# Sparse attention tower: the own key is excluded before the subtraction, and scores are copied before the drop

**Profiler page.** One profiled execution on the slowest core, in us unless ns is written; L12 is line 12 of the kernel. 1 busy time (PEld: TensorE's weight loads), 2 busy tenths in 40 slices (PEclk: granted clock), 3 DMA queues, 4 the chain that ended last, 5 costly groups with the idle time before them and its releaser, 6 DMA issues.

```text
span 2548.6 us, 47052 instructions
## 1 busy us (share of the span) xinstructions
PE 1986.8 (78%) x11274; PEld 1233.3 (48%) x11274; DVE 2315.3 (91%) x8692; ACT 1752.7 (69%) x3557; POOL 1927.9 (76%) x3018
## 2 busy tenths in 40 slices
PE   4773757778788888888888878887878888888885
PEld 2221325555555555555555555554555555555553
DVE  4663969999999999999999999999999999999993
ACT  2442437777777777777777777777777777877774
POOL 6631437888888888888888787888887888888883
PEclk8886969999999999999999999999999999999997
DMA  1000100000000000000000000000000000000000
GB/s 36 15 4 14 20 5 3 3 11 3 13 2 12 2 12 2 12 2 10 2 12 2 8 6 2 12 2 12 2 12 2 12 2 12 2 12 2 11 1 13
DMA packets 35760, 20.89 MB, mean 8 GB/s; under 512 B 21461, under 2 KB 32347, under 8 KB 35707
## 3 DMA queue, kind: packets, MB, share of 16 engines
q1 hardware_dynamic: 32118, 17.44, 2.9%
q0 software_dynamic: 2048, 2.10, 0.4%
q10 hardware_dynamic: 1541, 0.75, 0.1%
HBM read 13.91 MB, written 2.10 MB: 6 GB/s over the span
## 4 chain that ended last, share of the span: by engine, by line
DVE 62%; issue 11%; POOL 8%; ACT 2%; PE 2%; DVEq 1%; POOLq 0%; ACTq 0%
DVE c_largest L1570 17%; DVE c_left L1568 15%; DVE c_left_lesser L1560 7%; DVE c_greater L1531 7%; DVE c_greater L1558 6%; DVE c_greater L1562 6%; DVE c_largest L1572 6%; POOL c_masked L1492 2%; POOL c_lesser L1411 2%; POOL c_scores L1397 1%; POOL c_shift L1485 1%; POOL c_rstd L1462 1%; PE c_ps_s L1072 1%; POOL c_h L1449 0%; POOL c_both L1403 0%
## 5 line engine op out<-in xcount | busy, mean ns | idle before, releaser
L1091 PE MATMUL c_ps_o<-c_expT,c_vals 128*33 128x128 f32 x5120 | 663.4, 277 | 343.6 <-ACT c_expT L1275 341.3
L1091 PEld LDWEIGHTS c_ps_o<-c_expT,c_vals 128*33 128x33 f32 x5120 | 523.3, 112 | 586.7 <-ACT c_expT L1275 568.0
L1492 POOL TENSOR_TENSOR c_masked<-c_scores,c_masked 128x516 f32<-128x516 f32 x512 | 655.1, 1280 | 105.5 <-ACT c_masked L1265 99.1
L1265 ACT ACTIVATE c_masked<-c_scores,c_shift 128x516 f32<-128x516 f32 x512 | 371.2, 725 | 414.2 <-POOL c_shift L1485 411.2
L1072 PE MATMUL c_ps_s<-c_kT,c_qT 128*128 128x512 f32 x1024 | 549.0, 619 | 13.5 <-ACT c_kT L1237 13.5
L1568 DVE MATCH_REPLACE8 c_left<-c_largest,c_left 128x274 f32<-128x274 f32 x1024 | 434.3, 424 | 0.0
L1570 DVE MAX8 c_largest<-c_left 128x8 f32<-128x274 f32 x1024 | 433.5, 423 | 0.0
L1411 POOL TENSOR_TENSOR c_lesser<-c_both,c_greater 128x258 int32<-128x258 int32 x512 | 374.9, 732 | 54.1 <-DVE c_greater L1531 2.4
L1270 ACT ACTIVATE c_masked<-c_masked,c_shift 128x516 f32<-128x516 f32 x512 | 370.6, 724 | 59.9 <-POOL c_masked L1492 57.9
L1403 POOL TENSOR_TENSOR c_both<-c_scores 128x258 int32<-128x258 int32 x512 | 343.5, 671 | 42.6
L1275 ACT ACTIVATE c_expT<-c_ps_t 128x640 f32<-128x640 f32 x512 | 356.7, 697 | 12.2 <-PE c_ps_t L1081 11.7
(11 more groups left out here) (189 smaller groups left out, 2618.9 us busy)
## 6 DMA issues: line engine op xcount, KB each, us to landing
c_w_routed<-in_w_routed SPq DMA_DIRECT2D x64, 129.0 KB, 2.0
c_x_in<-normedT SPq DMA_DIRECT2D x32, 128.0 KB, 2.3
c_vals<-mem_v SPq DMA_DIRECT2D x128, 0.5 KB
out<-c_result SPq DMA_DIRECT2D x16, 128.0 KB, 2.0
e_w<-in_w_b SPq DMA_DIRECT2D x32, 32.5 KB, 1.8
hidden<-in_table,token_ids POOLq DMA_INDIRECT x64, 2.5
e_w<-in_L_ffn_W SPq DMA_DIRECT2D x32, 32.0 KB, 2.0
e_b<-in_b SPq DMA_DIRECT2D x32, 0.2 KB, 2.2
```

The costliest lines, as they stand in the source:

```text
L1091: last = nc.tensor.matmul(ps_o[0:HV, j * P:(j + 1) * P], vals[u][:, c, :], expT[j % 2][:, c, :], start=(c == 0), stop=(c == T))
L1265: nc.scalar.activation(masked[j % 2][:, :], scores[u][:, j, :], ACT.Relu, scale=-STEEP, bias=shift[:, j, 1:2]).then_inc(dropped, 1)
L1492: nc.gpsimd.tensor_tensor(masked[j % 2][:, :], scores[u][:, j, :], masked[j % 2][:, :], ALU.subtract) \
```

**Old kernel.**

| What | us |
|---|---|
| profiled execution | 2550.34 |
| its span | 2548.6 |
| VectorE busy in the span | 2315.3 (91%) |
| GpSimd busy in the span | 1927.9 (76%) |
| ScalarE busy in the span | 1752.7 (69%) |
| VectorE busy in 1200 to 1464 us (two batches, 16 heads) | 258.54 of 264 |
| ScalarE there, copies of queries and keys (L1234, L1237) | 9.3 + 2.4 |
| ScalarE there, feed-forward steps and the attended rows' copy | 24.1 |

**Task.**

```python
scores = einsum('bhnd,bhsd->bhns', q, k) * hd ** -0.5 * scale   # 512 queries x 516 keys
scores = where(diag, neg, scores)                # the own key is excluded
vk = top_k(scores, 32)[0][..., -1:]              # the 32nd largest of each row
scores = where(scores < vk, neg, scores)         # the others are dropped
out = einsum('bhns,bhsd->bhnd', softmax(scores), v)
```

**Change tried.** ScalarE's list now has the copy of the next head's score tile in front of the drop of the present tile. GpSimd's list has the exclusion of the own key in the next head's tile in front of its wait for the drop and the subtraction; the addition of the halves stays behind the subtraction. No operation is added or taken away.

```diff
@@ ScalarE, head
                 for j in range(T):
-                    drop(n, u, j)
                     if not last:
                         copy_scores(b, hh + 1, j)
+                    drop(n, u, j)
                     if j == 1 and not first:
                         copy_outputs(n - 1)
@@ GpSimd, head
                         take_greater(n + 1, j - 1)
+                    if not last:
+                        exclude_self(b, hh + 1, j)
                     pool.wait_ge(dropped, n * T + j + 1)
                     nc.gpsimd.tensor_tensor(masked[j % 2][:, :], scores[u][:, j, :], masked[j % 2][:, :], ALU.subtract) \
                         .then_inc(subtracted, 1)
                     if not last:
-                        exclude_self(b, hh + 1, j)
                         add_halves(n + 1, 1 - u, j)
```

**Predicted.** VectorE was taken to bound the attention stage at 16.5 us per head; after the change, serial tiles of 16.5 plus 1.2 side work make 17.7, so 128 heads lose 154 us: 2705 us, range 2590 to 2800.

**Effect.** The edit cost 5.2% of the run time.

The kernel became slower: 2683.06 us, median of 4 runs (2677.62 to 2690.64), against 2551.57 us (4 runs, 2551.04 to 2552.72) before. The ratio is 1.0517, with a 95% interval from 1.0489 to 1.0545. The difference is 131.5 us. The profiled execution took 2685.64 us, its span is 2683.9 us.

The account below looks back on a forecast made before the run.

Parts of the forecast that it names:

- A tile takes 3.4 us in series, the first 5.3 and the second 4.4.: ScalarE and GpSimd, per tile: copy, drop, subtraction, exponent in series take 3.4 us; waits for score matmuls make 5.3 and 4.4.
- the forecast 16.5: Changed kernel, one head: four tiles of 5.3, 4.4, 3.4 and 3.4 us sum to 16.5 us, without ScalarE's side work.
- Side work adds 1.2 us, so a head takes 17.7.: ScalarE's side work, 2.2 us per head, partly hides behind the score matmul; 1.2 counted, giving 17.7 us per head.
- the base: Attention stage before the change: VectorE's pace of 16.5 us per head, read from two batches of 16 heads.
- The 48.6 us in which VectorE waits for exclusions should largely go.: VectorE's pairing: 1.28 us of subtraction leaves the front of the exclusion; losing the 48.6 us wait alone gives about 2505 us.
- VectorE waiting again in the end: VectorE's pairing: with heads at 17.7 us, VectorE waits for exclusions again; no size given for this wait.
- The wait of 411 us in front of the drop was not room.: ScalarE's 411 us wait for shifts looks like room for a 0.58 us copy, but the copy previously ran under GpSimd's subtraction.
- only a gain: GpSimd's exclusion ahead of the subtraction: takes 1.28 us from in front of the exclusion, so VectorE's 48.6 us should largely go.

**Why the prediction was right, and where it missed.**

The forecast was slower, 2705 us in a range of 2590 to 2800; the time was 2683.06 us.

**The main cause.** Before the change a copy of scores ran behind the drop, in the time in which ScalarE waited for GpSimd's subtraction anyway, and could be late at little cost. After it, drop, subtraction and exponent stand behind the copy, and the copy waits for score matmuls that TensorE issues only after the last tile's exponent or after its values. This wait rose from 40.9 to 281.9 us. With the first two score tiles of a head issued earlier, and the change otherwise left as it is, the kernel took 2571.6 us: 111.4 of the 131.5 us were back. The same earlier issue in the kernel before gave only 10.5 us (2541.1), so about 101 us are the change's doing by this way.

**A part that the forecast did not have: the clock.** TensorE's granted clock, as a share of full speed, was 0.99 to 1.00 in every batch of eight heads read before the change. In the changed kernel it was 0.95 or 0.96 in eight of the fourteen batches read, and these took 142.9 to 144.2 us, against 140.5 in the three at 1.00, with the same instructions. By that difference about 30 of the 131.5 us stand in the batches at a lower clock (an estimate from the fourteen). With the early scores the clock was back at 0.99 to 1.00, and the batches took 134.9 to 135.8 us; so of the 111.4 us some 83 are the waits at a like clock, 5.2 us in each of 16 batches, and the rest came back with the clock. What made the clock fall in some batches and not in others was not tried.

**"A tile takes 3.4 us in series, the first 5.3 and the second 4.4."** This held for the head read from the trace: its tiles took 5.04, 4.23, 3.85 and 3.45 us, 16.57 against the forecast 16.5. The third tile's surplus has a step of side work in it (L1321, 0.67 us). It did not hold for two heads in eight, in which the next head's scores need new queries and keys, and ScalarE has to copy these first: their first tile took 7.9 and 8.2 us (6.2 and 6.5 before), the whole head 20.3 (17.7 and 18.1 before). The other six heads grew by 0.2 to 1.1 us each. So more than half of the loss lies in two heads of eight. The forecast had the copies of queries and keys as side work alone.

**"Side work adds 1.2 us, so a head takes 17.7."** Over the stage a head took 17.72 us. The forecast time was 22 us too high, mostly because the base was too low: 16.5 us for a head before, from one stretch of two batches, where the stage's mean is 16.66. The difference is 1.06 and not 1.2 us, and 1.06 x 127 = 134. That the sum came so near is partly luck. The head of 16.57 us already has side work in it; what lifts the mean to 17.72 are mostly the two long heads, and then the lower clock. At a clock of 1.00 a head took 17.6 us.

**"The 48.6 us in which VectorE waits for exclusions should largely go."** This step failed: the wait was 71.4 us after the change, and 44.3 with the scores early besides (44.8 with early scores alone). In the trace of the kernel before, 36.3 of the 48.6 us stand in front of the first tile of two heads in eight, those with new queries and keys. There ScalarE's copies of queries and keys delay the scores, and the subtraction in front of the exclusion is nearly hidden under this. One such tile of the kernel before:

```profile
1154.33 2.37 ACT L1234 ACTIVATE c_qT<-c_ps_s 32x512 f32<-32x512 f32 x4
...
1156.73 0.60 ACT L1237 ACTIVATE c_kT<-c_ps_s 128x512 f32<-128x512 f32 x1
...
1158.54 0.60 ACT L1260 ACTIVATE c_scores<-c_ps_s 128x512 f32<-128x512 f32 x1 [0.53 <-PE c_ps_s L1072]
...
1159.36 0.29 POOL L1397 TENSOR_SCALAR_AFFINE_SELECT c_scores<-c_scores 128x128 f32<-128x128 f32 x1
...
1159.69 0.43 DVE L1531 TENSOR_TENSOR c_greater<-c_scores 128x258 f32<-128x258 f32 x1 [1.08 <-POOL c_scores L1397]
```

The scores were there at 1159.14 and the exclusion began at 1159.36, so at most 0.22 us could be gained here, not the 1.28 us of a subtraction. In the changed kernel the same two tiles in 32 hold 47.8 of the 71.4 us.

**A step missing from the forecast: pairings under GpSimd's work.** The forecast also had VectorE waiting again in the end, which held, but the price stood in the wrong place. VectorE's idle time grew little (49.2 to 73.5 us); what grew was the pairing itself, from 463 to 673 ns, 107.7 us. The exclusion releases the pairing, and it now comes ahead of the subtraction: 115 of the 512 pairings began while GpSimd subtracted (none before) and took 1.09 us in the mean, and 158 began while it added halves (53 before) and took 0.72; an undisturbed one takes 0.41. The 107.7 us are mostly not a loss of their own: with a pairing that reads one input VectorE's busy time fell by 98 us, the kernel only by 33 (2650.1 us), and VectorE waited longer instead. On the kernel before, the same replacement moved nothing (2550.5 us). Of the 33 us, some 6 to 10 are left between batches of a like clock; the rest goes with the clock, and whether the collisions bear on the clock was not tried. These gains overlap with the 101 us, since the pairings shrank to 511 ns when the scores came early.

**The wait of 411 us in front of the drop was not room.** The forecast said so, and it held: the copy ahead of the drop alone gave 2742.4 us. For the exclusion ahead of the subtraction the forecast had only a gain; alone it gave 2840.2: the copy then stands between drop and subtraction, and GpSimd makes the next shift only behind the addition that follows, a ring of 4.02 us in the tile read from the trace.

**What stays open.** With the scores early, the changed kernel is still 30.6 us behind the kernel before with the same early scores (2571.6 and 2541.1). The traces show where: the two heads in eight with new queries and keys, whose scores could not be issued earlier, took 2.9 us more in each batch, about 46 us in 16, and the other six heads together 0.9 us less. The pairings were still longer (511 against 450 ns). Open is what lowered the clock, and how the loss divides exactly between waits, clock and collisions.

**What to carry to other kernels.**

Idle time in front of an operation is room for another one only if that one is ready by then, and if nothing on the way to the next engine had been hiding it; ask first under what it ran before. When two engines hand one tile back and forth, write down the whole ring from one tile's last step to the next tile's, with the producers of everything that is moved into it. Change the producer's order first (here the scores on TensorE), and only then the consumer's: alone, the earlier scores gave 10.5 us, while with them the change still cost 30.6. And ask of a wait that you want to remove what would end it next; here, in the tile read, the scores came only 0.22 us before the end of what was moved away.

**What the runs showed of the hardware.**

A pairing of VectorE that began while GpSimd worked on a two-input operation lasted until shortly after that operation's end: in the changed kernel's trace this holds for 288 of the 512 pairings, which ended 0.27 to 0.30 us after it. The other 224 took 0.41 us in the mean. The lines are of the changed kernel's timeline: a subtraction, GpSimd's additions of halves, and the pairings.

```profile
1296.69 1.27 POOL L1494 TENSOR_TENSOR c_masked<-c_scores,c_masked 128x516 f32<-128x516 f32 x1 [0.17 <-ACT c_masked L1265]
...
1296.81 1.44 DVE L1532 TENSOR_TENSOR c_greater<-c_scores 128x258 f32<-128x258 f32 x1
...
1386.47 0.64 POOL L1403 TENSOR_TENSOR c_both<-c_scores 128x258 int32<-128x258 int32 x1
...
1386.68 0.72 DVE L1532 TENSOR_TENSOR c_greater<-c_scores 128x258 f32<-128x258 f32 x1
...
1390.70 0.64 POOL L1403 TENSOR_TENSOR c_both<-c_scores 128x258 int32<-128x258 int32 x1
...
1391.00 0.63 DVE L1532 TENSOR_TENSOR c_greater<-c_scores 128x258 f32<-128x258 f32 x1
...
1395.23 0.40 DVE L1532 TENSOR_TENSOR c_greater<-c_scores 128x258 f32<-128x258 f32 x1
...
1403.55 0.65 POOL L1403 TENSOR_TENSOR c_both<-c_scores 128x258 int32<-128x258 int32 x1
...
1403.65 0.84 DVE L1532 TENSOR_TENSOR c_greater<-c_scores 128x258 f32<-128x258 f32 x1
```

Four of the five pairings shown end 0.29 us after GpSimd's end (1298.25 and 1297.96, 1387.40 and 1387.11, 1391.63 and 1391.34, 1404.49 and 1404.20). The one at 1395.23, which began after GpSimd's addition had ended at 1395.19, took 0.40. The longer one can be GpSimd's as well: with the copy ahead of the drop alone, the pairings stayed at 430 ns and the additions of halves grew from 671 to 818. So a wait for the other engine is counted as busy time of VectorE, and its 2422.2 us of busy time were not all work. The Trainium skill, SBUF — State Buffer, section "Who interferes with whom", says that a VectorE instruction with two SBUF inputs contends with a GpSimd instruction that reads SBUF, and one with a single input outside the two-port modes does not. The traces agree with both: the pairing with two inputs stretched to 673 ns in the mean, the replacement with one input stayed at 412, though 320 of the 512 began while GpSimd subtracted.

TensorE's granted clock and a batch's time went together. Each row below is one batch of eight heads, from the last exponent of the batch before to its own last exponent, with its length, the busy time and count of each engine (TensorE, its weight loads, VectorE, ScalarE, GpSimd), the mean granted clock as a share of full speed, and two figures of DMA. (A mean of 0.95 is a batch of which a part ran at the lower level, 1.2 in place of 2.4 GHz.) The first is of the kernel before, the next two of the changed kernel, the last of the changed kernel with the one-input replacement.

```profile
1304.67:1438.41 133.74, 109.25 (x663) 70.74 (x661) 131.00 (x483) 101.98 (x207) 110.80 (x179) 1.00 0.03 7
```

```profile
1365.43:1505.90 140.47, 110.02 (x663) 70.70 (x661) 137.25 (x483) 102.10 (x206) 109.91 (x179) 1.00 0.03 7
1505.90:1649.42 143.52, 116.21 (x663) 73.91 (x661) 138.36 (x483) 102.06 (x206) 109.87 (x179) 0.95 0.03 6
```

```profile
1355.42:1495.33 139.91, 111.35 (x663) 71.49 (x661) 131.44 (x515) 101.94 (x206) 104.73 (x179) 0.99 0.03 7
```

The same work took 3.05 us longer at 0.95 than at 1.00, and TensorE was busy 6.2 us longer in it. At 1.00 the changed kernel is still 6.7 us a batch behind the kernel before, so the clock is the smaller part of the loss. That the lower clock makes the batch longer, and not the reverse, fits TensorE's longer busy time, but no run sets it by itself.
